# Attention layers 1 and 2 of a graph network: the two stores of a turn move from SyncE to ScalarE

## The edit

`store_rows` and `store_fin` leave SP's program and enter ACT's, at the end of ACT's slot, three slots late both (the store of the next layer's rows was four late on SP). SP keeps the three loads. The conditions of all waits are the same.

```diff
@@ SP @@
-                def store_rows(n, k, j):
-                    c = k % 2
-                    sp.wait_ge(took_r, n * 2 + 2)
-                    sp.sem_inc(sp_tick, 1)
-                    sp.dma_start(next_rows[:, cols(n), :], r[c][:, :, :]).then_inc(r_stored[c], 16)
...
-                def store_fin(n, k, j, u):
...
-                    for u in groups:
-                        at_lap(lambda n, k, j: store_fin(n, k, j, u), j, k, 3)
-                    at_lap(store_rows, j, k, 4)
-
-                laps(sp, slot, 4)
+
+                laps(sp, slot, 0)
@@ ACT @@
+                def store_rows(n, k, j):
+                    c = k % 2
+                    act.wait_ge(took_r, n * 2 + 2)
+                    act.sem_inc(a_tick, 1)
+                    act.dma_start(next_rows[:, cols(n), :], r[c][:, :, :]).then_inc(r_stored[c], 16)
+
+                def store_fin(n, k, j, u):
+                    i = k % LAP
+                    act.wait_ge(fin_done, n * many + (u + 1))
+                    act.sem_inc(a_tick, 1)
+                    act.dma_start(out_rows[bass.ds(n * many + u, 1), :, :].rearrange("a p c -> (a p) c"),
+                                 Y[i][u][:, :, :].rearrange("p t c -> p (t c)")).then_inc(fin_stored[i][u], 16)
...
                     for u in groups:
                         at_lap(lambda n, k, j: norm(n, k, j, u), j, k, 3)
                     at_lap(lambda n, k, j: take_rows(n, k, j, 1), j, k, 3)
+                    for u in groups:
+                        at_lap(lambda n, k, j: store_fin(n, k, j, u), j, k, 3)
+                    at_lap(store_rows, j, k, 3)
```

More of the change, by code:

```diff
@@ L891, in attend @@
         ids_in = [sem(f"ids_in{c}") for c in two]
-        sp_tick, v_tick = sem("sp_tick"), sem("v_tick")
+        sp_tick, a_tick, v_tick = sem("sp_tick"), sem("a_tick"), sem("v_tick")
         built, q_done, q_turned, peaked, peak_turned, shifted, expd, dens, msg_done, mixed, took_h, rows_done, took_r = (
```

## The computation

```python
def gat_conv(x, src, dst, n, W, att_src, att_dst, bias, concat):
    xp = (x @ W).reshape(n, H, C)
    e = leaky_relu(a_src[src] + a_dst[dst], 0.2)     # a_src, a_dst: xp times att_src, att_dst
    ex = exp(e - segment_max(e, dst)[dst])
    alpha = ex / segment_sum(ex, dst)[dst]
    return segment_sum(xp[src] * alpha[:, :, None], dst) + bias
h = relu(gat_conv(x, ..., W1, ...)); h = relu(gat_conv(h, ..., W2, ...)); g = gat_conv(h, ..., W3, ...)
x = layernorm(x + g)
...
x = layernorm(x + relu(concat([x, agg]) @ U1 + c1) @ U2 + c2)   # agg: maximum of messages, 0 without edges
```

## The kernel as it stood

| what | us |
| --- | --- |
| time, median of 3 runs (lowest, highest) | 5680.61 (5663.51, 5696.22) |
| the profiled execution, and its span | 5683.19, 5681.4 |
| layer 1, first to last transpose of `a_dst` (L1018) | 1217.9 to 2235.1 |
| layer 2, first load of `a_dst` to last (L972) | 2331.6 to 3111.4 |
| 1400 to 2200 (layer 1): busy PE, DVE, ACT, POOL | 523.61, 381.55, 405.78, 282.98 of 800 |
| 2500 to 3050 (layer 2): busy PE, DVE, ACT, POOL | 469.07, 353.69, 281.33, 260.31 of 550 |
| the same stretches: granted TensorE clock; DMA share; GB/s | 0.81, 0.76; 0.44, 0.58; 124, 167 |
| from issue to landing, median: `a_ids`, `a_dst` of layer 1, `a_y`, the store of `a_r` | 6.6, 8.4, 8.2, 4.2 |

### One profiled run, no edit

The page is one execution under the profiler, slowest core; times in us unless marked ns, Lnnn a source line. Parts: engine busy times, 40 slices in busy tenths (PEclk is TensorE's granted clock), DMA queues, the critical chain, the costliest instruction groups (busy, mean ns, idle before and its releaser), DMA issues. The chain is left out here.

```text
span 5681.4 us, 104061 instructions
## 1 busy us (share of the span) xinstructions
PE 4289.1 (75%) x27824; PEld 3601.6 (63%) x27824; DVE 3394.8 (60%) x12196; ACT 2694.1 (47%) x5450; POOL 3130.7 (55%) x3164
## 2 busy tenths in 40 slices
PE   4689999946666666488888466555999979888886
PEld 3588899936555565477777344335999965444443
DVE  4366666644444444466666577777666656555664
ACT  2356676635454555255555344443666643333332
POOL 1467777773333332454444376634665647777776
PEclk9799999978788888577777677777999989999998
DMA  7999977734444444365555488863655533333331
GB/s 105 182 291 315 313 224 227 223 114 128 124 126 125 130 121 121 104 174 164 172 162 169 128 238 225 221 176 106 185 181 183 170 127 104 95 92 95 96 96 61
DMA packets 871015, 907.99 MB, mean 160 GB/s; under 512 B 193677, under 2 KB 601301, under 8 KB 870720
## 3 DMA queue, kind: packets, MB, share of 16 engines
q1 hardware_dynamic: 681776, 746.88, 43.9%
q0 software_dynamic: 88576, 156.29, 10.5%
q10 hardware_dynamic: 100368, 1.61, 1.6%
HBM read 482.26 MB, written 430.59 MB: 161 GB/s over the span
## 5 line engine op out<-in xcount | busy, mean ns | idle before, releaser
L947 POOL DMA_INDIRECT a_src<-table,k_src_i x392 | 383.6, 978 | 610.5 <-DVEq L1301 502.2
L1891 POOL TENSOR_TENSOR c_z<-c_sd,c_al 128x512 f32<-128x512 f32 x392 | 437.7, 1149 | 384.6 <-DVEq L1989 200.6
L947 POOL DMA_INDIRECT a_src<-table,k_gsrc_t_i x392 | 388.4, 991 | 389.7 <-DVEq L1301 279.5
L606 POOL DMA_INDIRECT d_xd<-in_x,k_dst_i x392 | 371.6, 948 | 316.1 <-issue 121.8
L1558 POOL DMA_INDIRECT w_src<-table,k_gsrc_i x392 | 374.6, 956 | 190.4 <-issue 100.9
L2161 POOL DMA_INDIRECT out_rows<-e_fin,k_first_i x392 | 387.4, 988 | 128.8 <-issue 118.6
L611 POOL DMA_INDIRECT table<-k_slot,k_mapped_i x392 | 383.1, 977 | 130.6 <-issue 130.6
L2154 POOL DMA_INDIRECT e_src<-table,k_gsrc_i x392 | 380.7, 971 | 119.5 <-issue 118.6
L1913 PE MATMUL c_pm<-k_W,c_zT 128*128 128x128 f32 x3136 | 420.6, 278 | 0.0
L1913 PEld LDWEIGHTS c_pm<-k_W,c_zT 128*128 128x128 f32 x3136 | 387.9, 195 | 0.0
L1018 PE MATMUL a_pT<-k_ident,a_dst 128*128 128x128 f32 x392 | 91.0, 377 | 371.2 <-DMA a_dst<-slot_x 371.2
(11 more groups left out here) (455 smaller groups left out, 12469.2 us busy)
## 6 DMA issues: line engine op xcount, KB each, us to landing
table<-d_r SPq DMA_DIRECT2D x196, 288.0 KB
table<-a_r SPq DMA_DIRECT2D x98, 576.0 KB, 4.2
table<-d_r SPq DMA_DIRECT2D x196, 272.0 KB
d_xin<-in_x SPq DMA_DIRECT2D x196, 256.0 KB
table<-d_x SPq DMA_DIRECT2D x196, 256.0 KB
a_ids<-edge_dst_row SPq DMA_DIRECT2D x98, 512.0 KB, 6.6
w_own<-table SPq DMA_DIRECT2D x98, 288.0 KB
a_dst<-table SPq DMA_DIRECT2D x49, 544.0 KB
```

The source lines that it names most:

```text
L606: g.indirect_dma_start(xd[i][:, t, :], None, A["x"][:, :], bass.IndirectOffsetOnAxis(ap=K["dst_i"][:, n * MG + t:n * MG + t + 1], axis=0)) ...
L947: g.indirect_dma_start(S[i][:, t, :], None, rows[:, :], bass.IndirectOffsetOnAxis(ap=idx[:, col:col + 1], axis=0)).then_inc(arrived[i], 16)
L1891: nc.gpsimd.tensor_tensor(z[b][t][:, :, :], sd[i][:, t, :].unsqueeze(1).to_broadcast([P, H, P]), al[b][:, t, :].unsqueeze(2).to_broadcast( ...
```

## Expected

The prediction took a late load of destination rows, behind two stores in SyncE's order, to bound layer 1. It summed 5681 - 215 (layer 1) - 25 (layer 2) = 5441 us and forecast 5440 us, 8 times in 10 between 5370 and 5540.

## Measured

The edit saved 7.1% of the run time.

| | us, median (lowest to highest) |
| --- | --- |
| before | 5681.2 (5663.51 to 5696.22) |
| after | 5274.8 (5261.55 to 5288.49) |
| ratio, 95% interval | 0.9286 [0.9248, 0.9324] |

The parts of the page of the changed kernel that answer to those of before: busy time by engine, and the granted clock in 40 slices.

What follows compares the result with a forecast made beforehand.

Steps and rivals of the forecast that it cites:

- SyncE's order bounds layer 1: Layer 1: the next dst load starts only behind two stores, so TensorE idles 7.1 us a turn and ScalarE 5.5 us.
- ids and dst would be there in time: Next turn's loads: with the stores on ScalarE they start about 10 us sooner and should be there when TensorE wants them.
- layer 1 wins 4.4 us a turn: Layer 1: net gain of about 4.4 us a turn, times 49, 215 us.
- The two losses: Layer 1: about 1.3 us a turn for two issues on ScalarE, and perhaps 0.5 us of new waiting for y.
- the prediction's two gains: Layer 1: at most 5.5 us a turn of ScalarE's waiting, and about 0.5 us from TensorE's better clock.
- ScalarE gains at most its 5.5 us of waiting a turn: Layer 1: ScalarE stands 203.4 us in 37 turns behind TensorE's pause, 5.5 us a turn, the most it can gain.
- pays 1.3 us for two issues, in full: Layer 1: two store issues, 0.7 us apart on SyncE, cost ScalarE about 1.3 us a turn, as it goes straight on.
- TensorE wins about 0.5 us a turn from a better clock: Layer 1: without its long pause TensorE may win about as much as y's new waiting costs, perhaps 0.5 us.
- the load of y keeps its place and costs perhaps 0.5 us a turn of new waiting: Layer 1: the load of y stays put while the turn shortens under it, perhaps 0.5 us of new waiting.
- in layer 2 little waits for loads, 0.8 us a turn: Layer 2: waits for loads are 26.8 us of 550; the issues mostly fit in ScalarE's 2.8 us a turn of waiting.
- it gains 25 us: Layer 2: put down at 0.5 us a turn, 25 us.
- the way to a slower kernel: Loads still late behind the y store's wait, ScalarE pays 1.3 us in 98 turns: about 5808 us; slower by over 0.5%: 0.04.

## Looking back

### Why the direction was right and the size was wrong

The main cause of the 406 us is the place of the loads in SyncE's program. SyncE works in order; before, it reached the loads of the next turn's edge numbers (ids) and destination rows (dst) only after the wait for ScalarE's norm, near the end of the slot, and after two stores. In layer 1 TensorE then paused 7.1 us a turn until the rows had landed. Both ways that were tried of starting them one turn sooner removed this. With both stores left on SyncE and only its order changed, y first, then ids and dst, then the stores, the kernel took 0.9261 [0.9241, 0.9281] of the time of before, where the change took 0.9286 [0.9248, 0.9324]. With the stores on ScalarE and the loads held until both stores had begun, it took 0.9928 [0.9900, 0.9956] and TensorE's pause was back at 6.6 us a turn.

Point by point, what the prediction said and what the runs showed:

- That SyncE's order bounds layer 1, and that ids and dst would be there in time: right. TensorE's wait for dst went from 7.1 us a turn to none, SyncE's wait moved from the norm (17.6 us a turn) to the landing of the store out of y's buffer (13.2 us), and ids and dst now start about a whole turn ahead of their use.
- That layer 1 wins 4.4 us a turn: its own terms, 5.5 us of ScalarE's waiting less 1.3 us for two issues, less 0.5 us of new waiting for y, plus 0.5 us from the clock, add up to 4.2 us. The turn became 6.0 us shorter. The two losses did not occur, and without them the prediction's two gains make just 6.0; that the gains had these sizes was not shown.
- That ScalarE gains at most its 5.5 us of waiting a turn and pays 1.3 us for two issues, in full: the price is the step that failed in layer 1. With the issues on ScalarE or, in the same order, on SyncE the layer had the same length (722.8 and 723.4 us), so no price of the two can be seen in it. ScalarE's next activation does start later behind them (at one place 0.54 us after TensorE's product where it was 0.04 us; its wait is 0.8 us a turn where it was 0.2), less than half of the 1.3 us: the first store starts while ScalarE's last activation still runs, and TensorE's product is awaited meanwhile. That even the 0.5 us does not lengthen the layer may be because ScalarE no longer sets the turn there, or because the clock was a little higher than with SyncE's new order (0.96 against 0.94); the runs do not separate these. With four issues a turn, each store cut in two, the price appeared: layer 1 was 79 us longer, 1.6 us a turn, and ScalarE idled 2.7 us a turn at the head of its slot behind its own issues; the clock was lower as well (0.89), and its share is not known.
- That TensorE wins about 0.5 us a turn from a better clock: about right or too small. Before, the matmuls behind the pause ran slowly: four transposes took 1.11 us, in the changed kernel 0.60 us. Filling the pause with idle multiplications while the loads stayed late shortened layer 1 by 40 us in its traced execution, 0.8 us a turn, and the whole time by 26 us (15 to 37), 0.5 us a turn, at a granted clock of 0.92 where it was 0.81; about half of the turns still began slowly, and the change reached 0.96. How much the last step to 0.96 adds was not measured. The Trainium skill says the same of the cause, in "TensorE: Matmul & The Clock Gate", section "HAM oscillation — how this bites in real kernels": a wait for a DMA between bursts of matmuls makes the next burst begin at the slower of the two clocks, 1.2 and not 2.4 GHz. The trace agrees, with 1.11 us against 0.60 us for the same transposes.
- That the load of y keeps its place and costs perhaps 0.5 us a turn of new waiting: no such wait came, since y kept its place in the program but not in time. SyncE used to begin it right behind 1 MB of ids and dst, and it landed 8.2 us after its issue; now the wait for a store (13.2 us a turn) lies between, y goes ahead of the next ids and dst, and it lands in 4.8 us (medians of layer 1). Putting it right behind ids and dst again, with SyncE's order changed and no store moved, cost 38 us in layer 1, 0.8 us a turn, and 34 us in layer 2: had y stayed there, the term would have been about right.
- That in layer 2 little waits for loads, 0.8 us a turn, and that it gains 25 us: this is the second step that failed, and the larger miss, since it gained 114 us. Only VectorE's wait for dst was counted, 26.8 us of 550. In the same stretch of layer 2, 2500 to 3050 us, the view of waits of the kernel before (us in total, times, longest) had two more lines:

```profile
PE a_pL L1038 <- DVEq L1235: 65.5, 33, 4.3
...
DVE a_same L1228 <- DMA a_ids<-edge_dst_row: 26.1, 18, 2.7
```

VectorE waited as long for ids, 26.1 us, as for dst; together 52.9 us in 33 turns, 1.6 us a turn or 78 us in 49 turns. TensorE's wait of 65.5 us is for VectorE's product that needs both, so at least in part it is the same delay handed on. The runs bear out these 78 us: with SyncE's order changed so that only ids and dst start sooner and y stays behind them, layer 2 became 83 us shorter, and with y ahead of them as well another 34 us shorter, 117 us in all, where the change gained 114. Why y's place is worth 34 us there is open, since no wait for y stands in the views of layer 2 before. In the changed kernel the line that answers to TensorE's wait, in layer 2, 2200 to 2650 us, is:

```profile
PE a_pL L1022 <- DVEq L1235: 17.2, 32, 0.6
```

TensorE's wait for VectorE fell from 2.0 us a turn to 17.2 / 32 = 0.5 us, and no wait for a load is left in that stretch. The clock rose with it, from 0.76 to 0.86: a matmul of layer 2 took 154 ns where it took 175 (397.44 us in 2588, 469.07 us in 2674), 1.8 us for the 81 of a turn (an estimate). TensorE is busy in 85% of the one stretch and 88% of the other, so this is a large part of the 2.3 us a turn by which the layer became shorter; the shares of the clock and of the waits overlap and were not separated.

- That the loads might still come late, since SyncE stands in the wait for the store out of y's buffer (the way to a slower kernel): it does stand there, longer than for anything else, but it is free again early in the slot, about a turn before the rows are used.

The Trainium skill, in "DMA: Bandwidth & Descriptors", section "Issuing engines are not separate DMA queues", says that transfers begun by different engines run on the same DMA engines, and that beginning them on several engines saves only the sequencer's time for the issue. The whole times agree: the new order on SyncE alone was as fast as with ScalarE's help (0.9261 and 0.9286). What held SyncE's sequencer up before was not the time of an issue but a wait, 17.6 us a turn, with the loads behind it.

### What to carry to other kernels

Read what a queue's issuer waits for, not only how busy the DMA engines are: if an engine that works in order has a store that waits for the end of a turn ahead of loads that wait for nothing, put the loads first, on the same engine or on another; here both ways gave 7%. When you price such a change, sum all waits for loads in the stretch (here ids and dst, not dst alone), and look at where each load stands among the bytes ahead of it: here the small load of y gained by going first, 38 and 34 us in the two layers. Ask of a price per issue on a compute engine whether it stands on the path: here two issues a turn left layer 1 as long as without them, and four made it 79 us longer.

### What the runs showed of the hardware that was not expected

- A transfer begun by ScalarE can start while ScalarE's last activation is still running: the store at 1706.56, the activation from 1706.33 to 1706.95.
- A later start of two loads cost more than the delay: in layer 1, starting ids and dst behind the two stores and not just after the norm put dst back by 1.6 us on average (2.6 against 1.0 us after the end of the norm) and made the layer 123 us longer (1032.7 against 909.7 us), 2.5 us a turn. The bytes of the stores ahead of them, and the clock after the longer pause, go into this; the shares were not separated.
- Filling most of TensorE's pause did not keep the clock up in every turn: with 2.4 us of waiting left (57.3 us in 24 turns) the granted clock of layer 1 was 0.92 on average, and about half of the turns still began at the lower level (four transposes in 1.11 us; 0.66 us in most of the others).
